# Weighting the expert results on chip and adding them to the output rows in the scatter DMA

**Profile.** One profiled execution on the slowest core, in us unless ns is written; L12 is line 12 of the kernel. 1 busy time (PEld: TensorE's weight loads), 2 busy tenths in 40 slices (PEclk: granted clock), 3 DMA queues, 4 the chain that ended last, 5 costly groups with the idle time before them and its releaser, 6 DMA issues.

```text
span 225.8 us, 3940 instructions
## 1 busy us (share of the span) xinstructions
PE 196.9 (87%) x1089; PEld 162.2 (72%) x1089; DVE 145.4 (64%) x378; ACT 90.9 (40%) x240; POOL 134.3 (59%) x142
## 2 busy tenths in 40 slices
PE   1977866998599899999999999999999999996695
PEld 1555744686388879779887798799879778874462
DVE  0699999779976688777764544755544444530485
ACT  0666433534414466557643334344333333329000
POOL 0137349227978818777777777777777777551000
PEclk9999999599769999999999999999999999997589
DMA  6940028656101666686333333223232333101996
GB/s 232 379 157 1 30 92 197 147 128 132 48 0 48 200 174 197 203 228 218 132 97 107 94 93 97 77 74 96 81 101 87 95 94 81 23 2 22 353 349 207
DMA packets 15494, 29.20 MB, mean 129 GB/s; under 512 B 2740, under 2 KB 10041, under 8 KB 15387
## 3 DMA queue, kind: packets, MB, share of 16 engines
q1 hardware_dynamic: 10675, 17.70, 27.0%
q0 software_dynamic: 4512, 10.37, 15.3%
q10 hardware_dynamic: 288, 0.89, 1.0%
HBM read 22.65 MB, written 8.26 MB: 137 GB/s over the span
## 4 chain that ended last, share of the span: by engine, by line
PE 48%; POOL 18%; DVE 13%; DMA 10%; issue 6%; ACT 1%; SPq 1%; POOLq 0%
PE bank L1064 14%; PE bank L1085 10%; POOL results L359 8%; POOL xg L352 7%; PE bank L926 6%; DMA arena<-results 4%; DMA xg<-rows,fetch_i 3%; PE bank L1049 3%; PE bank L1074 3%; PE bank L955 3%; POOL xn L325 2%; PE bank L1056 2%; DMA ca<-const_a 2%; DVE arena L597 2%; DMA results<-result,goal_i 2%
## 5 line engine op out<-in xcount | busy, mean ns | idle before, releaser
L359 POOL DMA_INDIRECT results<-result,goal_i x47 | 47.7, 1015 | 22.0 <-issue 11.6
L352 POOL DMA_INDIRECT xg<-rows,fetch_i x47 | 50.1, 1067 | 14.9 <-issue 12.4
L1064 PE MATMUL bank<-split,xg_hi 128*128 x188 | 47.7, 335 | 4.1 <-issue 2.9
L1085 PE MATMUL bank<-arena,e_ht 88*128 x188 | 48.2, 379 | 0.0
L1064 PEld LDWEIGHTS bank<-split,xg_hi 128*128 128x128 f32 x188 | 32.1, 188 | 8.8 <-issue 8.2
L781 DVE TENSOR_TENSOR e_h<-bank,e_silu 128x176 f32<-128x176 f32 x47 | 16.1, 342 | 30.6 <-ACT e_silu L521 30.1
L1085 PEld LDWEIGHTS bank<-arena,e_ht 88*128 88x128 f32 x188 | 31.9, 190 | 2.7 <-issue 0.2
L521 ACT ACTIVATE e_silu<-bank 128x176 f32<-128x176 f32 x47 | 14.9, 317 | 45.3 <-PE bank L1064 45.3
L1064 PE MATMUL bank<-split,xg_lo 128*128 x94 | 30.3, 322 | 0.0
L799 DVE COPY result<-bank 128x256 f32<-128x256 f32 x47 | 19.9, 423 | 13.4 <-PE bank L1085 13.4
L516 ACT CAST xg_hi<-bank 128x256 fp32r<-128x256 f32 x47 | 17.4, 373 | 25.5 <-PE bank L1049 24.8
(11 more groups left out here) (127 smaller groups left out, 291.7 us busy)
## 6 DMA issues: line engine op xcount, KB each, us to landing
e_raw<-w_in SPq DMA_DIRECT2D x16, 352.0 KB, 3.3
arena<-results SPq DMA_DIRECT2D x8, 512.0 KB, 7.6
arena<-w_in SPq DMA_DIRECT2D x1, 2816.0 KB
raw<-wpack SPq DMA_DIRECT2D x3, 385.0 KB, 7.4
x<-xr SPq DMA_DIRECT2D x4, 256.0 KB, 6.4
rows<-xn SPq DMA_DIRECT2D x4, 256.0 KB, 2.3
out_rows<-x SPq DMA_DIRECT2D x8, 128.0 KB, 3.8
xg<-rows,fetch_i POOLq DMA_INDIRECT x47
```

The lines of the kernel that those rows point to most:

```text
L352: pool.indirect_dma_start(out=xg[:, slot, :], out_offset=None, in_=rows[:, :], in_offset=bass.IndirectOffsetOnAxis(ap=fetch_i[:, j:j + 1], ...
L359: pool.indirect_dma_start(out=results[:, :], out_offset=bass.IndirectOffsetOnAxis(ap=goal_i[:, j:j + 1], axis=0), in_=result[:, slot, :], ...
L1064: ins = pe.matmul(dst, a[:, par, half, :], split[:, bass.ds(e, 1), w, cols].rearrange("p a n -> p (a n)"), start=False, stop=half == KD - ...
L1085: ins = pe.matmul(dst, e_ht[:, par, half, :], w2[:, bass.ds(e, 1), half, :].rearrange("p a n -> p (a n)"), start=half == 0, stop=half == 1)
```

**Starting point.**

| | before |
|---|---|
| median of 3 runs | 228.64 us (228.22 to 229.38) |
| the profiled execution | 227.61 us |
| its span | 225.8 us |
| PE busy | 196.9 us (87%) |
| DVE busy | 145.4 us (64%) |
| ACT busy | 90.9 us (40%) |
| POOL busy | 134.3 us (59%) |
| mean granted TensorE clock | 0.947 |

**Computes.**

```python
x = x + attention(layernorm(x), ctx)
h = layernorm(x)                                   # 1024 rows of 256
scores = softmax(h @ gate_w.T)                     # 16 experts
_, indices = top_k(scores, 4)
dense_w = zeros(T, 16).at[arange(T)[:, None], indices].add(take(scores, indices))
for e in range(16):                                # inner size 176
    a = silu(h @ w1[e].T + b1[e]) * (h @ w3[e].T + b3[e])
    y += dense_w[:, e:e + 1] * (a @ w2[e].T + b2[e])
z = silu(h @ sw1.T + sb1) * (h @ sw3.T + sb3) @ sw2.T + sb2
return x + y + z
```

**Modification.** VectorE, at the copy of a tile's product to `result`, multiplies each row by its gate weight. The weight comes with the row: `rows` has 16 more columns, the weights of the row for all 16 experts (zero where not chosen), and the fetch brings them. The scatter adds its rows to the output tensor in device memory; before it, SyncE has written the residual and the shared part there. An unused pair goes to one of 128 spare rows behind the output. As a row can be in several tiles, each adding DMA waits until the one before it has landed (`added`). The second bias is row 97 of the down weights in their first half, against a row of ones in `e_ht`. The fetch has eight buffers in place of four, and GpSimd issues in the order: add tile j, fetch tile j+8. The stage that loaded, weighed and summed the results is gone.

```diff
-SKIP = 2 * CH * P
+RW = D + E
+XRING = 8
+KH = 97
...
-        w2 = arena[0:IH, :].rearrange("p (e k d) -> p e k d", e=E, k=2)
-        picked = arena[:, :].rearrange("p (t k d) -> p t k d", t=TT, k=TOPK)
+        w2 = arena[0:KH, :].rearrange("p (e k d) -> p e k d", e=E, k=2)
...
-                        sp.dma_start(rows[b * L:(b + 1) * L, :].rearrange("(t p) d -> p t d", p=P),
+                        sp.dma_start(rows[b * L:(b + 1) * L, 0:D].rearrange("(t p) d -> p t d", p=P),
                                      xn2[:, 2 * b:2 * b + 2, :]).then_inc(rows_out, 16)
                     sp.wait_ge(attn_done, B)
-                    sp.dma_start(arena[0:IH, :], w2_in).then_inc(w2_in_s, 16)
-            for e in range(WRING, E):
+                    sp.dma_start(arena[0:KH, :], w2_in).then_inc(w2_in_s, 16)
+                    sp.wait_ge(cb_in, 16)
+                    sp.dma_start(out[T:T + P, :], cb[:, 0:D]).then_inc(spare_out, 16)
+                    sp.wait_ge(dense_ready, 1)
+                    sp.dma_start(rows[:, D:RW].rearrange("(t p) e -> p t e", p=P), dense[:]).then_inc(dense_out, 16)
+            def write_base(b):
+                sp.wait_ge(base_ready, b + 1)
+                sp.dma_start(out[b * L:(b + 1) * L, :].rearrange("(t p) d -> p t d", p=P),
+                             x1[:, 2 * b:2 * b + 2, :]).then_inc(base_out, 16)
+
+            load_expert(3)
+            load_expert(4)
+            write_base(0)
+            write_base(1)
+            load_expert(5)
+            write_base(2)
+            write_base(3)
+            for e in range(6, E):
                 load_expert(e)
-            for n in range(RING):
-                sp.wait_ge(scattered[n], turn_of(TILES - 1 - (TILES - 1 - n) % RING))
-            sp.wait_ge(t_down, TILES)
-            for t in range(TT):
-                sp.dma_start(picked[:, t], results[t * TOPK * P:(t + 1) * TOPK * P, :]
-                             .rearrange("(k p) d -> p k d", p=P)).then_inc(picked_in[t], 16)
-            for t in range(TT):
-                sp.wait_ge(y_done, t + 1)
-                sp.dma_start(out[t * P:(t + 1) * P, :], x1[:, t, :]).then_inc(stored, 16)
-            sp.wait_ge(stored, 16 * TT)
+            sp.wait_ge(base_out, 16 * B)
+            sp.wait_ge(spare_out, 16)
+            sp.wait_ge(added, 16 * TILES)
...
+            pool.memset(e_ht[:], 0.0).then_inc(ones_ready, 1)
+            pool.wait_ge(ones_ready, 1)
+            pool.memset(e_ht[KH - 1:KH], 1.0).then_inc(ones_ready, 1)
+            pool.wait_ge(ones_ready, 2)
...
-            last_token, last_result = pool.to_reg(T - 1), pool.to_reg(CH * P - 1)
-
-            def fetch(j, slot):
-
-                pool.indirect_dma_start(out=xg[:, slot, :], out_offset=None, in_=rows[:, :],
+            last_token, last_spare = pool.to_reg(T - 1), pool.to_reg(T + P - 1)
+
+            def fetch(j):
+
+                pool.indirect_dma_start(out=xg[:, j % XRING, :], out_offset=None, in_=rows[:, :],
                                         in_offset=bass.IndirectOffsetOnAxis(ap=fetch_i[:, j:j + 1], axis=0),
-                                        bounds_check=last_token, oob_is_err=False).then_inc(fetched[slot], 16)
-
-            def scatter(j, slot):
+                                        bounds_check=last_token, oob_is_err=False).then_inc(fetched[j % XRING], 16)
+
+            def add_rows(j):
 
                 pool.wait_ge(t_result, j + 1)
-                pool.indirect_dma_start(out=results[:, :],
+                if j:
+                    pool.wait_ge(added, 16 * j)
+                pool.indirect_dma_start(out=out[:, :],
                                         out_offset=bass.IndirectOffsetOnAxis(ap=goal_i[:, j:j + 1], axis=0),
-                                        in_=result[:, slot, :], in_offset=None, bounds_check=last_result,
-                                        oob_is_err=False).then_inc(scattered[slot], 16)
-
+                                        in_=result[:, j % RING, :], in_offset=None, bounds_check=last_spare,
+                                        oob_is_err=True, compute_op=ALU.add).then_inc(added, 16)
+
+            pool.wait_ge(dense_out, 16)
             pool.wait_ge(fetch_ready, 1)
-            fetch(0, 0)
-            fetch(1, 1)
+            fetch(0)
+            fetch(1)
             low(4, 0)
-            fetch(2, 2)
-            fetch(3, 3)
+            fetch(2)
+            fetch(3)
             low(5, 1)
+            for j in range(4, XRING):
+                fetch(j)
             pool.wait_ge(goal_ready, 1)
-
-            def tile(j, slot, par):
-                if j + RING < TILES:
-                    pool.wait_ge(t_xt, j + 1)
-                    fetch(j + RING, slot)
-                if j > 1:
-                    scatter(j - 2, (slot - 2) % RING)
-
-            each_tile(tile)
-            for j in range(TILES - 2, TILES):
-                scatter(j, j % RING)
+            pool.wait_ge(spare_out, 16)
+            pool.wait_ge(base_out, 16 * B)
+
+            for j in range(TILES):
+                add_rows(j)
+                if j + XRING < TILES:
+                    fetch(j + XRING)
...
-                act.copy(e_ht[:, par], bank[0:IH, H_T + par, 0:2 * P].rearrange("p (k s) -> p k s", k=2)).then_inc(t_ht_copied, 1)
-
-            def tile(j, slot, par):
+                act.copy(e_ht[0:IH, par], bank[0:IH, H_T + par, 0:2 * P].rearrange("p (k s) -> p k s", k=2)).then_inc(t_ht_copied, 1)
...
-            act.wait_ge(dense_done, 1)
-            act.copy(dense_t[:, :], bank[0:E, 0:2, :].rearrange("e n q -> e (n q)")).then_inc(dense_copied, 1)
-            act.wait_ge(weight_ready, 1)
-            for t in range(TT):
-                for c in range(2):
-                    ins = act.activation(diag[:, t, c, :], cb[:, IDENT:IDENT + P], ACT.Copy, scale=weight[:, t, 2 + c:3 + c])
-                ins.then_inc(diag_ready, 1)
...
-                dve.wait_ge(weight_exp_done, 1)
+                dve.wait_ge(exp2_done, 1)
                 link(dve.reduce_sum(lg_sum[:], lg_exp[:], AX.X))
                 link(dve.reciprocal(lg_sum[:], lg_sum[:]))
-                dve.tensor_tensor(weight[:], weight[:], lg_sum[:].unsqueeze(2).broadcast_to((P, TT, TOPK)),
-                                  ALU.mult).then_inc(weight_ready, 1)
-
-            def weights_by_expert():
-                dve.wait_ge(weight_ready, 1)
-                link(dve.tensor_tensor(hit[:], hit[:], weight[:].unsqueeze(3).broadcast_to((P, TT, TOPK, E)), ALU.mult))
-                dve.reduce_sum(lg_exp[:], hit[:].rearrange("p t k e -> p t e k"), AX.X).then_inc(dense_ready, 1)
+                link(dve.tensor_tensor(dense[:], lg_exp[:], lg_sum[:].unsqueeze(2).broadcast_to((P, TT, E)), ALU.mult))
+                dve.wait_ge(chosen_ready, 1)
+                dve.tensor_tensor(dense[:], dense[:], chosen[:], ALU.mult).then_inc(dense_ready, 1)
...
-            def copy_result(j, slot, par):
+            def expert(j):
+                return dve.value_load(owner_i[0:1, j:j + 1], min_val=0, max_val=E - 1)
+
+            def weigh_result(j, par):
+                e = expert(j)
                 dve.wait_ge(t_down, j + 1)
                 if j >= RING:
-                    dve.wait_ge(scattered[slot], turn_of(j) - 16)
-                dve.tensor_copy(result[:, slot, :], bank[:, DOWN + par, 0:D]).then_inc(t_result, 1)
-
-            def tile(j, slot, par):
+                    dve.wait_ge(added, 16 * (j - RING + 1))
+                dve.tensor_scalar(result[:, j % RING, :], bank[:, DOWN + par, 0:D],
+                                  xg[:, j % XRING, bass.ds(e + D, 1)], None, ALU.mult).then_inc(t_result, 1)
...
-            def finish(t):
-
-                dve.wait_ge(weighted, t + 1)
-                dve.wait_ge(second_added, t + 1)
-                dve.tensor_tensor(x1[:, t, :], bank[:, 2 + t % SUMS, 0:D], x1[:, t, :],
-                                  ALU.add).then_inc(y_done, 1)
-
-            for t in range(TT):
-                if t == TT - 1:
-                    finish(t - 1)
-                dve.wait_ge(picked_in[t], 16)
-                dve.scalar_tensor_tensor(x1[:, t, :], picked[:, t, 0, :], weight[:, t, 0:1], x1[:, t, :],
-                                         ALU.mult, ALU.add).then_inc(first_added, 1)
-                if 0 < t < TT - 1:
-                    finish(t - 1)
-                dve.wait_ge(first_added, t + 1)
-                dve.scalar_tensor_tensor(x1[:, t, :], picked[:, t, 1, :], weight[:, t, 1:2], x1[:, t, :],
-                                         ALU.mult, ALU.add).then_inc(second_added, 1)
-            finish(TT - 1)
+            weigh_result(TILES - 1, (TILES - 1) % 2)
...
-            pe.wait_ge(dense_ready, 1)
-            pe.wait_ge(t_ht_copied, TILES)
-            for t in range(TT):
-                ins = pe.transpose(bank[0:E, t // 4, t % 4 * P:(t % 4 + 1) * P], lg_exp[:, t, :], ident)
-            ins.then_inc(dense_done, 1)
```

(164 more changed lines are left out.)

**Predicted.** The prediction took the chain of 47 adds, each waiting for the landing before it, to bound the kernel: 89 + 47 x 4.1 = 282 us of span, plus 2 us between span and time, about 284 us, between 262 and 310 us.

**After the run.** New time over old: 1.796, so slower.

| | before | after |
|---|---|---|
| median | 229.01 us (228.22 to 229.62, 4 runs) | 414.54 us (410.96 to 418.63, 4 runs) |
| ratio, 95% interval | | 1.796 (1.785 to 1.807) |
| span of the profiled execution | 225.8 us | 409.1 us |
| first and last scatter (or add) starts | 84.9 and 203.4 us | 186.0 and 401.5 us |
| mean interval between two | 2.58 us | 4.68 us |

The change makes the kernel 80% slower. The spans differ by 183.3 us, and this table splits that into three stretches: up to the first add +101.2 us, from the first to the last add +96.9 us, and behind it -14.8 us. Of the first stretch the prediction had 4 us.

The account below looks back on a forecast made before the run.

Parts of the forecast that it names:

- The direction and its reason: Whole kernel: slower, chance 0.93, because overlapping scatters become a chain, each issued only after the one before has landed.
- the first add at about 89 us: Start of the tile loop: the first add needs the base rows in memory, so starts near 89 us, 4 us later.
- Each add waits for the landing of the one before: Tile loop: the 47 scatters become a chain, each issued only after the one before has landed.
- A link of 4.1 us: One add to the next: 1.02 instruction, 2.5 landing, about 0.2 semaphore, 0.4 us adding.
- the median landing of 2.5 us: Scatter in the loop: 2.5 us to landing, read as counted behind the 1.02 us instruction.
- its strongest rival: Tile loop: 2.5 us counts from instruction start, adding is free; link 2.8 us, about 223 us; chance of faster 0.06.
- the price of adding: Each scatter's transfer must also read the row it adds to: 0.4 us, an estimate.
- waking GpSimd from the semaphore to the next instruction: End of each link in the loop: about 0.2 us for the semaphore.
- The saving of 18.9 us behind the loop: After the loop: loading, weighing, summing and storing, 225.8 - 206.9 = 18.9 us, are removed.
- The fetch fits into the wait: Tile loop on GpSimd: the 1.03 us fetch fits into the wait for the add's landing.
- TensorE, VectorE and the eight buffers lie off the path: Tile loop: eight fetch buffers and VectorE's extra register load are off the path; TensorE waits, four result buffers from the chain.

**Why the prediction was wrong.**

The direction and its reason held, and the size did not: 284 us with a range of 262 to 310 us was forecast, and 414.54 us were measured. The ratio and the sums here go by 411.24 us, as said with the result.

**The step that failed: the first add at about 89 us, 4 us later than the first scatter of the kernel before.** It started at 186.0 us. This is the largest single cause of the slowdown, 94 of 182 us. To carry the second bias as a row, the change makes the down weights 97 partitions high instead of 88, still loaded by one DMA. This load ran on one of the 16 DMA engines, with a share of 0.06 and 27 GB/s, and TensorE had no work from 59 to 161 us. SyncE was held up behind the load for 118 us in all, and the last part of the shared weights came 104.5 us after it was wanted. Loading 96 partitions and 1 partition by two DMAs, with all else as changed, took 317.08 us, 94.2 us less, and the first add then started at 86.9 us. Padding the load of the kernel before to 97 partitions, and nothing else, took 327.94 us, 98.6 us more. The prediction named no cost for this load, which grows by only 10% in bytes. The Trainium skill, "DMA: Bandwidth & Descriptors", section "Why a DMA increments its semaphore by 16 and not by 1", says that a DMA uses the largest number of engines up to 16 that divides the slowest dimension of both its source and its destination. By that rule 97, a prime, gets one engine, 96 gets sixteen, and 88 gets eleven. This case's traces agree in all three: a share of 0.06 for 97 partitions, of 1.00 to 1.13 for 96, and of 0.69, which is 11/16, for 88 (kernel before, 44.7 to 52 us, where nothing else moves).

**Each add waits for the landing of the one before, and that chain paces the loop.** Right. With the load in two parts, splitting the adds over two tensors with a chain each took 75.1 us off (317.08 to 241.94 us), and GpSimd's own work of 3.25 us became the pace.

**A link of 4.1 us, from 1.02 + 2.5 + 0.2 + 0.4 us.** Too small. The steady link was 4.6 us and the mean 4.68 us. Three terms were off, and the first nearly cancels the second. First, the median landing of 2.5 us was read as counted from the end of the instruction. It counts from the start, as a piece of 3.78 us in the chain of waits beside the median of 3.8 us shows, so 1.02 us was counted twice. The single last scatter of the kernel before, 3.53 us, was a slow one and misled; the forecast's other reading, kept there for its strongest rival, was the right one. Second, the price of adding was put at 0.4 us, with no row behind it, and is 1.3 us: with plain writes in place of the adds, in the same chain, the landing fell from 3.8 to 2.5 us, the mean interval from 4.81 to 3.52 us and the time from 317.08 to 260.39 us. Third, waking GpSimd from the semaphore to the next instruction took 0.77 us, not 0.2 us, a term that also had no row. So 2.5 + 1.3 + 0.8 = 4.6 us. That 4.1 us came as near as it did is luck in part, as the term counted twice offset the price of adding. Over 46 intervals the forecast's link was 0.58 us below the mean, 27 us. With the 97 us of the late start (186.0 for 89 us) and 3.5 us more from the start of the last add to the end (7.6 us for 4.1 us), that makes the 127 us between the forecast of 284 us and the 411.24 us.

**The saving of 18.9 us behind the loop.** Mostly there: from the start of the last scatter to the end it was 22.4 us and is 7.6 us, 14.8 us less. Both numbers have one landing in them, 3.5 us in each. Behind the last landing 4.1 us are left, for which the prediction had nothing.

**The fetch fits into the wait, and TensorE, VectorE and the eight buffers lie off the path.** Right: after the add GpSimd fetches in 1.05 us and then mostly sits idle for another 1.5 to 2.2 us. TensorE's lower mean clock, 0.772, goes with its idle time: it is 0.50 in the hole, the mean is 0.865 with the load in two parts, and 0.955 with two chains on top of that.

In sum: the main cause is the load of the down weights over 97 partitions on a single DMA engine, 94.2 of the 182 us (98.6 us when it was put alone into the kernel before). The remaining 317.08 - 229.01 = 88.1 us are the serial adds (about 46 x (4.81 - 2.58) = 103 us) less the 15 us saved behind the loop. Of those 103 us, 59 are the price of adding, 46 x (4.81 - 3.52), and 43 the chain itself, 46 x (3.52 - 2.58). Even with the load in two parts the change loses.

**What to carry to other kernels.**

When a diff changes the partition count of a transfer, look at the count itself and not only at the bytes: here a load over 88 partitions ran on 11 DMA engines, over 97 on one and over 96 on 16, and splitting off the 97th row took away the whole hole. When a transfer must wait for the one before it, cost a link by its landing from the start of the instruction plus the wake-up, and compare with the pace of the loop; work that overlapped at 2.58 us a tile became a chain at 4.7 us. Before reading a column of the profile as a term of a sum, find out from which moment it counts, by a row that shows the same thing in the chain.

**What the runs showed of the hardware that was not expected.**

One DMA engine moved 27 GB/s by itself, and a slow transfer on it held up not only later transfers but SyncE too, whose next three issues took 39, 10 and 69 us instead of 0.4 us. An adding indirect DMA of 128 rows of 1 KB took 1.59 us on GpSimd instead of 1.03 us and landed after 3.8 us instead of 2.5 us, with 144 packets instead of 48; two of them in flight on different tensors, started 1.9 and 2.7 us apart, did not slow each other (each chain kept its link of 4.5 to 4.6 us). From a landing to GpSimd's next indirect DMA 0.77 us passed, where the pause between two indirect DMAs that wait for nothing is 0.30 us.
